# A DLRM interaction tower: eight tables picked by one-hot products for all samples, a straight-line program in place of a loop

**Profiler page.** How to read it: one execution, slowest core, us unless ns; L and a number is a source line. 1 busy time by engine, 2 the same in 40 slices (tenths; PEclk the granted TensorE clock), 3 DMA queues, 4 the chain that set the end, 5 groups by cost and what they waited for, 6 DMA issues and landing times.

```text
span 146.0 us, 4619 instructions
## 1 busy us (share of the span) xinstructions
PE 116.7 (80%) x1923; PEld 106.5 (73%) x1923; DVE 71.6 (49%) x226; ACT 39.9 (27%) x129; POOL 86.8 (59%) x91
## 2 busy tenths in 40 slices
PE   2909593566939999999889957997999995488994
PEld 2809592565928989998678947985899993385992
DVE  0299920000465799578705606762889115219101
ACT  0000022000630926431515430070274305028011
POOL 4589877772005777777777777777877777500000
PEclk9995569975555999999999996899999999857999
DMA  2844444445998432222222112221111222200000
GB/s 53 163 153 151 152 150 162 167 161 166 271 245 234 161 94 60 55 58 58 54 53 54 52 44 52 54 54 54 54 51 48 54 58 61 54 0 4 0 4 1
DMA packets 6426, 13.04 MB, mean 89 GB/s; under 512 B 2410, under 2 KB 2535, under 8 KB 6410
## 3 DMA queue, kind: packets, MB, share of 16 engines
q1 hardware_dynamic: 3592, 6.91, 15.9%
q0 software_dynamic: 2688, 5.51, 14.5%
q10 hardware_dynamic: 130, 0.38, 0.9%
HBM read 12.80 MB, written 0.00 MB: 88 GB/s over the span
## 4 chain that ended last, share of the span: by engine, by line
POOL 38%; DMA 20%; issue 16%; PE 9%; SPq 9%; DVE 5%; POOLq 1%; ACT 1%; DVEq 0%
POOL rows L283 38%; DMA pid_i<-picked_ids 16%; SPq L248 8%; DMA rows<-table,idx_now 3%; PE p_mlp L645 2%; DVE z L236 2%; PE p_et L750 2%; PE p_mlp L750 1%; PE p_et L607 1%; PE p_pick L750 1%; DVE onehot L326 1%; POOLq L69 1%; DVE res L334 1%; PE p_gram L738 1%; ACT pid L447 0%
## 5 line engine op out<-in xcount | busy, mean ns | idle before, releaser
L283 POOL DMA_INDIRECT rows<-table,idx_now x84 | 85.3, 1015 | 39.0 <-issue 24.7
L326 DVE TENSOR_SCALAR onehot<-pid,prow 125x128 bf16 (+1 forms) x96 | 16.6, 273 | 19.4 <-ACT pid L447 19.4
L607 PE MATMUL p_et<-ident,rows 128*128 128x128 f32 x84 | 17.3, 304 | 10.9 <-DMA rows<-table,idx_now 8.4
L638 PE MATMUL p_mlp<-z,w1z_sb 128*128 128x128 f32 x168 | 22.3, 288 | 0.0
L607 PEld LDWEIGHTS p_et<-ident,rows 128*128 128x128 f32 x84 | 11.1, 153 | 14.1 <-DMA rows<-table,idx_now 10.3
L638 PEld LDWEIGHTS p_mlp<-z,w1z_sb 128*128 128x128 f32 x168 | 21.2, 204 | 0.1
L225 ACT COPY z<-p_gram 27x112 f32<-27x112 f32 x56 | 13.7, 244 | 26.8 <-PE p_gram L621 20.2
L225 DVE COPY z<-p_gram 27x112 f32<-27x112 f32 x56 | 15.0, 268 | 8.5 <-PE p_gram L621 5.9
L566 PE MATMUL p_mlp<-onehot,tab 125*128 125x128 f32 x64 | 11.1, 345 | 6.7 <-DMA tab<-picked_tables 6.7
L566 PEld LDWEIGHTS p_mlp<-onehot,tab 125*128 125x128 f32 x64 | 10.1, 249 | 7.6 <-DMA tab<-picked_tables 7.6
L216 DVE COPY ct<-p_et 128x384 f32<-128x384 f32 (+1 forms) x12 | 7.5, 624 | 16.4 <-PE p_et L607 16.3
(11 more groups left out here) (62 smaller groups left out, 122.5 us busy)
## 6 DMA issues: line engine op xcount, KB each, us to landing
tab<-picked_tables SPq DMA_DIRECT2D x6, 500.0 KB
w1z_sb<-w1z SPq DMA_DIRECT2D x7, 256.0 KB
rows<-table,idx_now POOLq DMA_INDIRECT x84, 2.6
pid_i<-picked_ids SPq DMA_DIRECT2D x3, 250.0 KB
w_sb<-w SPq DMA_DIRECT2D x1, 512.0 KB
pid<-picked_ids ACTq DMA_DIRECT2D x1, 375.0 KB
x_rows<-x SPq DMA_DIRECT2D x1, 256.0 KB, 9.7
w1x_sb<-w1x SPq DMA_DIRECT2D x1, 256.0 KB
```

The source lines that it names most:

```text
L283: pool.indirect_dma_start(out=rows[:, slot, :], out_offset=None, in_=table, in_offset=bass.IndirectOffsetOnAxis(ap=idx_now[:, u, g:g + 1], ...
L326: last = nc.vector.tensor_scalar(onehot[k][:, c, :], ids_now, prow[:, c:c + 1], None, ALU.is_equal)
L607: last = nc.tensor.transpose(p_et[tile % ET_BANKS][:, k * P:(k + 1) * P], rows[:, slot, :], ident[:])
L638: last = nc.tensor.matmul(p_h1[n], w1z_sb[:, g, n * P:(n + 1) * P], z[:, g, :], start=False, stop=(g == JB - 1))
```

**Timings so far.**

- time, median of 3 runs: 147.34 us (147.01 to 147.34)
- span of the profiled execution: 146.0 us
- TensorE busy: 116.7 us (80%)
- GpSimd busy: 86.8 us (59%)
- VectorE busy: 71.6 us (49%)
- ScalarE busy: 39.9 us (27%)
- moved by DMA: 13.04 MB, mean 89 GB/s
- chain that ended last: GpSimd 38%, DMA 20%, issue 16%, TensorE 9%

**Task.**

```python
e = jnp.stack([tbl_0[ids[:, 0]], ..., tbl_25[ids[:, 25]]], axis=1)      # 512 x 26 x 128
combined = jnp.concatenate([e, r_dense_x[:, None, :]], axis=1)          # 512 x 27 x 128
interact = jnp.einsum('bfd,bgd->bfg', combined, combined)
z = interact[:, _TRIU_I, _TRIU_J]                                       # 351 pairs
h = jnp.concatenate([z, r_dense_x], axis=1)                             # 479
h = jnp.maximum(h @ W_top1 + b_top1, 0.0)                               # 512
h = jnp.maximum(h @ W_top2 + b_top2, 0.0)                               # 256
y = h @ W_top3
```

**Patch.** Eight tables are picked by one-hot products, each for all 512 samples at once and before any product of two vectors; 18 are gathered, one table and 128 samples to a gather (72 gathers), into a buffer that holds two turns. A picked table is split into two float32r parts, and both parts are multiplied by the float32r one-hot matrix of 512 columns. The loop becomes a straight line, the row offsets are no longer added on the chip, the dense rows stand in spare rows of `z` (loaded there by DMA) instead of in a product of their own, and the weights of the first layer are one load. Some lines of the diff, cut to its core:

```diff
-PICKED = [5, 6, 11, 12]
-PICKED_ENDS = [16, 17]
+PICKED = [5, 6, 11, 12, 16, 17, 18, 19]
+GATHERED = [f for f in range(F) if f not in PICKED]
...
+            for k in range(1, NP):
+                if k >= PIDS:
+                    sp.wait_ge(s_onehot[k - PIDS], 1)
+                sp.dma_start(pid[k % PIDS][:], pick_ids[k:k + 1, :].broadcast_to([P, B])).then_inc(s_pid[k], 16)
+                if k >= TABS:
+                    sp.wait_ge(s_lo[k - TABS], 1)
+                sp.dma_start(tab[k % TABS][:], pick_tables[k]).then_inc(s_tab[k], 16)
+                if k == 2:
+                    sp.dma_start(xt_sb[:], xt).then_inc(s_xt, 16)
+            for j in range(QUADS):
+                sp.dma_start(z[QP * j + NF:QP * (j + 1), :, :], xz[j]).then_inc(s_xz, 16)
+            sp.dma_start(w1_sb[:], w1).then_inc(s_w, 16)
             sp.dma_start(w2_sb[:], w2).then_inc(s_w, 16)
...
+            for t in range(TURNS):
+                if t < 2:
+                    pool.wait_ge(s_idx[t], 16)
+                for b in range(BANKS):
+                    n = t * BANKS + b
+                    if t >= 2:
+                        pool.wait_ge(s_et[n - 2 * BANKS], 1)
+                    for g in features_of(b):
+                        pool.indirect_dma_start(
+                            out=rows[:, (t % 2) * G + g, :], out_offset=None, in_=tables[g],
+                            in_offset=bass.IndirectOffsetOnAxis(ap=idx_sb[:, t * G + g:t * G + g + 1], axis=0),
+                        ).then_inc(s_row[n], 16)
...
+            def one_hot(k):
+                dve.wait_ge(s_pid[k], 16)
+                if k >= 2:
+                    dve.wait_ge(s_pick[k - 2], 1)
+                for c in range(PICK_K):
+                    last = nc.vector.tensor_scalar(onehot[k % 2][:, c, :], pid[k % PIDS][:], prow[:, c:c + 1], None,
+                                                   ALU.is_equal)
+                last.then_inc(s_onehot[k], 1)
+            def rest(k):
+                dve.wait_ge(s_hi[k], 1)
+                nc.vector.tensor_tensor(lo[k % 2][:], tab[k % TABS][:], hi[k % 2][:].bitcast(fp32), ALU.subtract)\
+                    .then_inc(s_lo[k], 1)
...
+            for k in range(NP):
+                one_hot(k)
+                rest(k)
+            dve.wait_ge(s_w, 16 * 5)
+            products(0)
...
+            def high(k):
+                act.wait_ge(s_tab[k], 16)
+                if k >= 2:
+                    act.wait_ge(s_pick[k - 2], 1)
+                nc.scalar.copy(hi[k % 2][:], tab[k % TABS][:]).then_inc(s_hi[k], 1)
+            def column(k):
+                act.wait_ge(s_pick[k], 1)
+                nc.scalar.copy(ct[:, :, FIRST_PICK + k], p_ab[k % 2][:]).then_inc(s_column[k], 1)
...
+            act.wait_ge(s_w, 16 * 5)
+            products(0)
...
+            def pick(k):
+                if k >= 2:
+                    pe.wait_ge(s_column[k - 2], 1)
+                pe.wait_ge(s_hi[k], 1)
+                pe.wait_ge(s_onehot[k], 1)
                 for c in range(PICK_K):
+                    nc.tensor.matmul(p_ab[k % 2][:], hi[k % 2][:, c, :], onehot[k % 2][:, c, :], start=(c == 0), stop=False)
+                pe.wait_ge(s_lo[k], 1)
+                for c in range(PICK_K):
+                    last = nc.tensor.matmul(p_ab[k % 2][:], lo[k % 2][:, c, :], onehot[k % 2][:, c, :], start=False,
+                                            stop=(c == PICK_K - 1))
+                last.then_inc(s_pick[k], 1)
...
+            pick(0)
+            transposes(0, 0)
...
+            pick(7)
+            transposes(1, 1)
+            products(0)
+            transposes(1, 2)
+            layer1(0, 0)
+            transposes(1, 3)
+            layer1(0, 1)
+            transposes(1, 4)
+            layer2(0)
+            products(1)
+            layer3(0)
+            transposes(2, 0)
+            layer1(1, 0)
+            transposes(2, 1)
+            layer1(1, 1)
+            layer2(1)
+            layer3(1)
+            transposes(2, 2)
+            transposes(2, 3)
+            transposes(2, 4)
+            products(2)
...
+            transposes(3, 4)
+            products(3)
+            layer1(3, 0)
+            layer1(3, 1)
+            layer2(3)
+            layer3(3)
```

More of the change, by code:

```diff
@@ L47, with interaction_kernel @@
 JB = GW // QUADS
+SPARE = QP - NF
 N1 = H1 // P
 N2 = H2 // P
[L50 to L60, removed]
+TABS = 3
+PIDS = 4
+WARM_UP = 24
+def interaction_kernel(nc, xt, xz, idx, pick_ids, pick_rows, pick_tables, w1, b1, w2, b2, w3, tables, out):
     fp32 = mybir.dt.float32
-    bf16 = mybir.dt.bfloat16
-    fp16 = mybir.dt.float16
+    fp32r = mybir.dt.float32r
     i32 = mybir.dt.int32
@@ L77, in sem @@
             return ctx.enter_context(nc.semaphore(name))
[L80 to L99, removed]
+        idx_sb = sb("idx_sb", [P, TURNS * G], i32)
+        rows = sb("rows", [P, 2 * G, D])
+        prow = sb("prow", [P, PICK_K])
+        pid = [sb(f"pid{k}", [P, B], i32) for k in range(PIDS)]
+        tab = [sb(f"tab{k}", [P, PICK_K, D]) for k in range(TABS)]
+        hi = [sb(f"hi{k}", [P, PICK_K, D], fp32r) for k in range(2)]
+        lo = [sb(f"lo{k}", [P, PICK_K, D], fp32r) for k in range(2)]
+        onehot = [sb(f"onehot{k}", [P, PICK_K, B], fp32r) for k in range(2)]
+        xt_sb = sb("xt_sb", [P, B])
         ident = sb("ident", [P, P])
[L101 to L104, removed]
+        ct = sb("ct", [P, B, GW])
+        z = sb("z", [P, JB, B])
+        w1_sb = sb("w1_sb", [P, JB, H1])
         w2_sb = sb("w2_sb", [P, N1, H2])
@@ L121, in interaction_kernel @@
+        p_h2 = [pb(f"p_h2{n}", [P, 2, TILE_B]) for n in range(N2)]
         p_warm = p_gram[1][:].rearrange("p b g -> p (b g)")[:, 0:P]
[L122 to L131, removed]
+        p_y = p_h2[0][0:1, 1, :]
@@ L153, in interaction_kernel @@
[L153 to L160, removed]
+        s_pad = sem("s_pad")
+        s_hi = [sem(f"s_hi{k}") for k in range(NP)]
+        s_lo = [sem(f"s_lo{k}") for k in range(NP)]
@@ L161, in interaction_kernel @@
+        s_onehot = [sem(f"s_onehot{k}") for k in range(NP)]
+        s_pick = [sem(f"s_pick{k}") for k in range(NP)]
+        s_column = [sem(f"s_column{k}") for k in range(NP)]
+        s_dense = sem("s_dense")
+        s_et = [sem(f"s_et{n}") for n in range(TURNS * BANKS)]
+        s_ct = [sem(f"s_ct{n}") for n in range(TURNS * BANKS)]
         s_gram = [sem(f"s_gram{u}") for u in range(UNITS)]
@@ L163, in interaction_kernel @@
         s_z_act = [sem(f"s_z_act{u}") for u in range(UNITS)]
[L164 to L169, removed]
+        s_h1p = [sem(f"s_h1p{h}") for h in range(2)]
+        s_h1 = [sem(f"s_h1{h}") for h in range(2)]
+        s_h2p = [sem(f"s_h2p{n}") for n in range(N2)]
+        s_h2 = [sem(f"s_h2{n}") for n in range(N2)]
@@ L227, in copy_z @@
             last.then_inc(finished[u], 1)
[L229 to L239, removed]
@@ L241, in _ @@
         @block.sync
         def _(sp):
-            first = GATHERS + SLOTS
-            sp.dma_start(ids_sb[:, 0:first], ids[:, 0:first]).then_inc(s_ids, 16)
-            sp.dma_start(ids_sb[:, first:], ids[:, first:]).then_inc(s_ids_later, 16)
-            sp.dma_start(prow[:], picked_row).then_inc(s_prow, 16)
-            for k in range(len(PICKED_ALL)):
-                sp.dma_start(tab[k][:], picked_tables[k]).then_inc(s_tab[k], 16)
-                if k == 0:
-                    sp.dma_start(x_rows[:], x).then_inc(s_x, 16)
@@ L359, in next_indices @@
-            def next_indices(i, u):
-                for t in range(TPT):
-                    dve.wait_ge(s_et[u * TPT + t], done(i - 1))
-                nc.vector.tensor_copy(idx_now[:, u, :], idx_all[:, bass.ds((i - 1) * SLOTS + u * GATHERS, GATHERS)])\
-                    .then_inc(s_idx[u], 1)
-            def products(i, u):
-                copy_z(dve, nc.vector.tensor_copy, i, u, range(0, QUADS, 2), s_z_dve)
-            dve.wait_ge(s_ids_later, 16)
-            later = GATHERS + SLOTS
@@ new lines, in rest, with bank, products, relu_h1 @@
+            def rest(k):
+                dve.wait_ge(s_hi[k], 1)
+                nc.vector.tensor_tensor(lo[k % 2][:], tab[k % TABS][:], hi[k % 2][:].bitcast(fp32), ALU.subtract)\
+                    .then_inc(s_lo[k], 1)
+            def bank(t, b):
+                copy_bank(dve, nc.vector.tensor_copy, t, b)
+            def products(t):
+                for u in range(UNITS):
+                    copy_z(dve, nc.vector.tensor_copy, t, u, range(0, QUADS, 2), s_z_dve)
+            def relu_h1(t):
+                dve.wait_ge(s_h1p[0], t + 1)
+                if t > 0:
+                    dve.wait_ge(s_h2p[N2 - 1], t)
+                for n in range(N1 // 2):
+                    last = nc.vector.tensor_scalar(h1[:, n, :], p_ab[0][:, n * P:(n + 1) * P], b1_sb[:, n:n + 1], 0.0,
+                                                   ALU.add, ALU.max)
+                last.then_inc(s_h1[0], 1)
@@ new lines, in _ @@
+            dve.wait_ge(s_w, 16 * 5)
```

(256 more changed lines are left out.)

470 lines of the change are left out of this document (69 added, 401 removed).

**Forecast.** The prediction took the weights' landing, then TensorE's turns, to bound the kernel: 82 us, 4.3 of z copies, 9.7 of first-turn layers, 57 for three more turns and 2 for output gave 155 us, range 138 to 170.

**Outcome.** Run time went up by 2.1%.

The changed kernel took 150.78 us (median; 149.15 to 152.98) against 147.34 us for the kernel before: ratio 1.0209, 95% interval 1.0133 to 1.0285. The profiled execution has a span of 149.4 us (before 146.0). The prediction was 155 us, so the sign held and the size did not.

What follows compares the result with a forecast made beforehand.

Steps and rivals of the forecast that it cites:

- the sign: Whole kernel: slower than the kernel before, chance 0.72; faster had 0.25, within 0.3% 0.03.
- TensorE's chain takes over from the gathers: After the front: gathers end near 100 us, inside TensorE's work, which is the path from the weights' landing on.
- the loads had about 103: Front: of 157 GB/s moved while gathers ran beside loads, gathers take 54, leaving the loads about 103 GB/s.
- the weights land at 82 us: Front: about 9.2 MB of SyncE's loads at 103 to 115 GB/s land at 82 to 91 us; 82 taken.
- The prediction's way to faster, 135 us: Front: loads run at 242 GB/s, VectorE's one-hot work ends it near 60 us, 135 us in all; faster had 0.25.
- 19 us a turn: TensorE, each turn: 16.9 us of layers, products and transposes plus 2.1 of z copies not fully covered.
- the sum: Whole kernel: 82 us to the weights, 4.3 z copies, 9.7 first turn's layers, 57 three more turns, 2 output.

**Why the prediction was right about the direction and wrong about the size.**

**What the change did.** The main cause of the 2% is the order of TensorE's program in the front, the stretch before the first products. It puts transposes of gathered rows between the eight picks, and stands still for 13.1 us at two of them, with picks behind them that need no gathered row, because loads running at the same time hold the gathers back (one issued at 30.2 us landed after 12.6; the median of all 72 is 2.9). With the picks moved ahead of the transposes, and nothing else, the kernel took 143.53 us: 7.3 less than the change and 2.9% less than the kernel before. What the change removed, twelve gathers and an early pause of GpSimd, was real and is lost behind that: the last gather was issued at 105.5 us in place of 125.6, and TensorE, with the copies that it waits for, then set the end. A second cause of like kind stands in the products: 8.3 us of idle time for which the profile names no cause, of which more below.

**Right: TensorE's chain takes over from the gathers.** The prediction said that the gathers would end near 100 us, before TensorE's work, and that turns of 19 us would follow one another on TensorE. The last gather was issued at 105.5. The first layers of the four turns started at 70.7, 90.0, 112.0 and 135.8 us, so the turns took 19.4, 22.0 and 23.8.

**Wrong: "the loads had about 103" GB/s, so that the weights land at 82 us.** This is the step that failed, and with it the path built on it, in which everything waits for that landing. The prediction took the kernel before at 157 GB/s while gathers ran beside its loads, and took off 54 for the gathers. In the changed kernel the first layer's weights landed at 45 us (issued at 29.6, landed 15.8 later) and the last of the five loads that z waits for at 49.5, well before the first products at 62.9; these waited for picks that stood behind transposes. Loads and gathers together moved 373 GB/s, not 157. The picks were not paced by the loads either: SyncE, which issues the tables' loads, stood 18.2 us waiting for VectorE to free their buffers (who waited for whom: us, times, longest):

```profile
SPq L158 <- DVE lo L205: 18.2, 5, 3.9
```

The rate of the kernel before was taken for a price of gathers beside loads; it was a price of 125 partitions. With the picked tables put back on 125 partitions alone, the rate fell to 157 GB/s with the loads' queue on 4.9 engines' worth of time, and the kernel took 168.81 us. The slow stretch of before and its fast one (242 GB/s) differed in two things, gathers running and the shape of what was loaded, and the prediction looked at one. The trace of before held a sign of it: its loads' queue has 28.3% of sixteen engines' time in the slow stretch, that of 4.5 engines, and 91.8% in the fast one (DMA view of before, 14 to 34 us and 34 to 46 us):

```profile
q1 hardware_dynamic: 564, 2.23, 28.3%
...
q1 hardware_dynamic: 1613, 2.79, 91.8%
```

The prediction's way to faster, 135 us, had named the fast rate, but as one for a stretch without gathers. The rate came, and more; what kept the time from 135 is 4.7 us of front (first layer at 70.7 us, not 66) and the 10.1 us that the next paragraph finds in the turns and the end.

**Mis-sized: 19 us a turn.** The first turn's layers began 15.6 us earlier than the sum had them (70.7 for 86.3, which is 82 and 4.3 of z copies), three turns took 65.2 us in place of 57, and the last turn's layers with the output 13.6 in place of 11.7: 155 - 15.6 + 8.2 + 1.9 is 149.5, the span to 0.1 us. So two errors of opposite sign met, and that 155 came so near is luck. The 8.2 us were not in any row of the kernel before, whose products came in stretches of 128 records with slower work between them and lost 0.2 us to issue. The changed kernel runs 256 at a stretch and loses 8.3 us in five holes, idle times of 1.1 to 2.1 us between two products for which the profile names no cause. With twelve unused transposes put in the middle of each turn's products the holes shrank to 1.6 us and the kernel took 147.25 us, 3.5 less with more work; and each of the five holes ends 2.1 to 2.7 us after a packet of 16 KB on the instruction queue. TensorE was short of instructions there, by the best reading of it; no row names it. After each such stretch and the wait for z the granted clock was down: the first half of the first layer took 4.99 us at a mean clock of 0.65 and the second, same work, 3.29 at 1.00, in the first turn; about 1.6 us in each of the four turns. The holes are not what brings the clock down, or not alone: with the unused transposes the first turn had no hole, and that first half still took 4.91 us.

**Right: the sign, though for half the wrong reason.** The change did lose time in the front, but it was not the loads' bandwidth that made it long: late loads would have had picks waiting for tables, and what was seen is picks waiting behind transposes. Nor was the front enough for the sign: with the order put right alone the change is 2.9% faster than the kernel before, and with most of the holes filled alone (147.25 us) it is no longer slower. The prediction had neither, so the sign too is in part luck. The range of 138 to 170 held the time; a forecast change of 7.7 us met a measured one of 3.4.

**Left open.** With the loads of dense rows and weights issued later (148.82 us), or the weights alone (150.11), the ratio to the kernel before fell from 1.0209 to 1.0021 and 1.0057. The first products then started 5.8 and 2.3 us earlier, but the profiled executions ended where the changed kernel's did (spans of 149.3 and 149.8 us against 149.4). With the dense rows alone issued later, one execution of four took 137.36 us, less than any with the picks first, and it has no profile: what the loads can cost in all stays open. How far the holes and the lower clock each cost, apart from one another, was not separated.

**What to carry to other kernels.**

An engine's program is a queue: work that needs nothing late should not be put behind work that waits for a gather, however well the two seem to interleave on paper. A rate read from one stretch of a trace belongs to the shapes loaded there; before it is carried over, ask which of them stays, the partition count first (here 128 in place of 125 more than doubled the rate). Long stretches of very short matmuls can have holes in which TensorE seems to be short of instructions; here slower work put between them cost nothing.

**What was not expected of the hardware.**

- Loads onto 125 partitions ran at 157 GB/s together with the gathers, at a DMA share of 0.48; onto 128 at 373, at 1.01.
- Four loads of 70 KB each onto five partitions, in pieces of 14 KB, made a 1.8 MB load beside them take 15.8 us in place of 8.3. By the Trainium skill, page "DMA: Bandwidth & Descriptors", section "Why a DMA increments its semaphore by 16 and not by 1", a load onto five partitions runs on five engines; no row here counts them for these loads.
- The page of the profile counts 12 instruction packets with 0.20 MB in the changed kernel, and products of 13 ns a record (13.4 us for 1024) seem to outrun them, with holes of 1.1 to 2.1 us that each end 2.1 to 2.7 us after such a packet. The Trainium skill, page "Runtime: NRT & Kernel Launch", section "Instruction fetch mechanics", has blocks of 16 KiB, which agrees with 0.20 MB in 12, and calls the cost of a block's edge mostly hidden; by this reading, here it was not.
- Adding 6 us of unused work to the engine on the critical path made the kernel 3.5 us faster.
